# Moving the three boundary casts of a graph convolution by half a chunk

## The chip, the cores and the metric

The kernel runs on one core of one Trainium2 chip. Its metric is the device time of one launch in microseconds (us); the time of a kernel is the median of its runs. TensorE does matrix products, VectorE (DVE in the profile) elementwise work and reductions, ScalarE (ACT) activations and copies, GpSimd (POOL) elementwise work here, and SyncE (SP) issues transfers. Each engine works through its own list of instructions in order, and waits at a semaphore where the list says so.

## The reference, cut to what matters

Two graph layers over 6250 nodes and 200000 edges, each with a residual and a layer norm. The second one is what the change touches:

```python
gate = silu(edge_attr @ W1.T + b1) @ W2.T + b2
ei, ej = emb[atom_z[src]], emb[atom_z[dst]]
gate = gate + sum(ei * (ej @ adaptW.T), axis=-1, keepdims=True)
msg  = gate * h[dst] * (cw * node_mult[dst])[:, None]
agg  = segment_sum(msg, src, num_segments=N)
tot  = segment_sum(node_mult[dst], src, num_segments=N)
x    = h + agg / clip(tot, 1e-8)[:, None]        # then layer norm, gamma, beta
```

`h` has 48 features per node, an embedding `emb` has 32. `cw` is a cosine cutoff of the edge's length.

## The kernel before, in words

Earlier stages sort the edges by blocks of 128 nodes, so that the edges of one source block and one destination block lie in one tile of 128 slots, work out the gate of each edge, build an adjacency table and run five propagation steps. The change lies in the last large stage, the function `convolve`, which takes the span from about 3087 to 4110 us.

`convolve` walks over the 49 source blocks S. A source block is cut into four chunks of 13, 12, 12 and 12 destination blocks (`NCK` = 4, `CUT`); a chunk is called here by its place c0, c1, c2, c3, and chunks are numbered through (k in the code). Three source blocks stand written out in the body of a hardware loop: the first three before it, then the loop over 15 turns, then the last block by itself. So the loop jumps back 14 times.

For one chunk:

- VectorE compares the lane numbers of a chunk with the partition's index: `c_ohT`, one-hot matrices, by `spread` (L1498). It does so two chunks ahead.
- TensorE multiplies these with the source block's embeddings (L1653, into `cE`), and with the table of the destination nodes (L1662, into `cG`). At c0 a thirteenth destination block goes by L1656.
- ScalarE copies `cE` out of PSUM (L1603; it stands in the rows as `h_all`, whose space it shares).
- VectorE multiplies the two (L1544 and L1545, `c_pr`), sums (L1553, `c_ad`), makes a second set of one-hot matrices from the slots' source lanes (`sources`, L1514, `c_ohs`), and multiplies the sum with the edge's factor (L1556, `c_ac`).
- ScalarE adds this to the gate of each edge, 12 or 13 instructions L1587 (function `gate_and_adapt`).
- VectorE multiplies it with the destination's features (`messages`, L1524 and L1525, `c_msg`); this is done one chunk late, behind L1556 of the next chunk.
- GpSimd splits the messages into bf16 parts by two subtractions, L1463 and L1465.
- TensorE adds them up over the source lanes (`sums`, L1637, into `cO`), three chunks late. At c3 VectorE brings the finished block's sums out of PSUM (`take_sums`, L1531).

Once in a source block, the lane numbers of the block after next are prepared, and this is what the change concerns. VectorE's `take_ends` casts three strips of the loaded rows to bf16 (L1488 and L1489 write `c_ends`, L1491 writes `c_sl`) and then raises a semaphore. TensorE's `turn_lanes` waits for it in its chunk c3, behind L1662, and transposes `c_ends` (L1619, into the same PSUM bank `cE`). ScalarE's `copy_lanes` (L1578) waits in its chunk c3 for the transposition, behind L1603 and ahead of the twelve L1587 for chunk c2. SyncE stores the result and loads it again, spread over all partitions (L1416, L1426), and VectorE's `spread` uses it one source block later.

The order on each engine is the order in which `body` is written for that engine; there is no planner. The three lines the change speaks of:

```python
pe.wait_ge(s_ends, S + 1)                       # L1618, in turn_lanes
copy_lanes(it * UN + u + 2, False)              # L1605, ScalarE, chunk c3
gate_and_adapt(it, (k - 1) % (UN * NCK), i - 1) # L1607, right behind it
```

Of the kernel before, what the change touches and what calls it, by code (L numbers as in the profile page):

```python
# [54 lines left out]
def gnn(nc, x, src, dst, edge_attr, edge_weight, node_type, node_vec, W1, b1, W2, b2, emb, adaptW, gamma, beta, out):  # L55
# [11 lines left out]
    with ExitStack() as ctx:  # L67
# [1263 lines left out]
        def convolve(agg, dst_h, spare):  # L1331
# [6 lines left out]
            with ExitStack() as c:  # L1338
                tabp = sb("c_tabp", [P, NB, 3, WD], BF16, c)
                NCK, UN = 4, 3  # L1340
# [52 lines left out]
                def source_blocks(eng, body):  # L1393

                    for k in range(UN * NCK):
                        body(0, k, k, False)
                    with eng.Fori(1, TRI) as it:
                        for k in range(UN * NCK):
                            body(it, k, it * (UN * NCK) + k, False)
                    for k in range(NCK):  # L1400
                        body(TRI, k, TRI * (UN * NCK) + k, True)
# [3 lines left out]
                with nc.Block() as block:  # L1405
# [63 lines left out]
                    def _(dve):  # L1469
# [12 lines left out]
                        def take_ends(S, u, first, turn):  # L1482

                            dve.wait_ge(s_rows[u], turn * (16 * (ND // DG)) + 16 * (ND // DG))
                            if not first:
                                dve.wait_ge(s_LT, S)
                            e = lambda a, b: rows[:, u, a:b, H + 1:H + 3]
                            nc.vector.tensor_copy(ends[:, 0:2 * CUT[1]].rearrange("p (e j) -> p e j", e=2), e(0, CUT[1]).rearrange("p j e -> p e j"))  # L1488
                            nc.vector.tensor_copy(ends[:, 2 * CUT[1]:].rearrange("p (c e j) -> p c e j", e=2, j=CUT[2] - CUT[1]),  # L1489
                                                  e(CUT[1], NB).rearrange("p (c j) e -> p c e j", c=NCK - 1))  # L1490
                            nc.vector.tensor_copy(sl2[:, u, :, :], rows[:, u, 0:NB, H + 1:H + 2].to_broadcast([P, NB, 2])).then_inc(s_ends, 1)  # L1491

                        def spread(k, S_of):

                            c_ = k % NCK
                            n = wide(c_)
                            dve.wait_ge(s_lb[c_], S_of * 16 + 16)
                            nc.vector.tensor_scalar(ohT[:, k % 2, 0:2 * n, :].rearrange("p m e -> p (m e)"), lanes[:, c_, 0:2 * n * P], idx[:, :], None,  # L1498
                                                    ALU.is_equal).then_inc(s_ohT, 1)
# [8 lines left out]
                        def sources(it, k, i):  # L1508

                            u, c_ = k % (UN * NCK) // NCK, k % NCK  # L1510
                            n = wide(c_)
                            if started(it, k, NCK):
                                dve.wait_ge(s_O, i - (NCK - 1))
                            nc.vector.tensor_tensor(ohs[:, c_, 0:n, :].rearrange("p j (a t) -> p j a t", t=2), twos.unsqueeze(1).to_broadcast([P, n, P // 2, 2]),  # L1514
                                                    sl2[:, u, CUT[c_]:CUT[c_ + 1], :].unsqueeze(2).to_broadcast([P, n, P // 2, 2]), ALU.is_equal).then_inc(s_oh, 1)

                        def messages(it, k, i):

                            c_ = k % NCK
                            dve.wait_ge(s_gx, i + 1)  # L1520
                            if started(it, k, NCK):
                                dve.wait_ge(s_O, i - (NCK - 1))
                            if c_ == 0:
                                nc.vector.tensor_tensor(part(c_, 0)[:, 2 * QB, :], gx[:, k % 2, 2 * QB, :], es[:, k % 2, WQ:WQ + W1c], ALU.mult)  # L1524
                            nc.vector.tensor_tensor(banks(part(c_, 0)[:, 0:2 * QB, :]), banks(gx[:, k % 2, 0:2 * QB, :]),  # L1525
                                                    g_of(k)[:, :, :, 0:W1c], ALU.mult).then_inc(s_msg, 1)

                        def take_sums(S):

                            dve.wait_ge(s_O, S * NCK + NCK)  # L1530
                            nc.vector.tensor_reduce(agg[:, bass.ds(S, 1), :].rearrange("p o w -> p (o w)"),  # L1531
                                                    pO[:, 0:W3].rearrange("p (t w) -> p w t", w=W1c), AX, ALU.add).then_inc(s_agg, 1)

                        def body(it, k, i, last):
                            u, c_ = divmod(k, NCK)
                            S = it * UN + u
                            n = wide(c_)

                            dve.wait_ge(s_G, i + 1)
                            dve.wait_ge(s_es, i + 1)  # L1540
                            if started(it, k, 1):
                                dve.wait_ge(s_ad, i)
                            if c_ == 0:
                                nc.vector.tensor_tensor(pr[:, 2 * QB, :], es[:, k % 2, 2 * QB * G:WQ], es[:, k % 2, WQ + W1c:WQ + WD], ALU.mult)  # L1544
                            nc.vector.tensor_tensor(banks(pr[:, 0:2 * QB, :]), banks(es_of(k, 0, 2 * QB)), g_of(k)[:, :, :, W1c:WD],  # L1545
                                                    ALU.mult).then_inc(s_pr, 1)
                            if c_ == NCK - 1 and started(it, k, NCK):
                                take_sums(S - 1)
                            if not last or k + 2 < NCK:
                                k_a = k + 2  # L1550
                                spread(k_a, it * UN + k_a // NCK)
                            dve.wait_ge(s_pr, i + 1)
                            nc.vector.tensor_reduce(ad[:, k % 2, 0:n], pr[:, 0:n, :], AX, ALU.add).then_inc(s_ad, 1)  # L1553
                            sources(it, k, i)
                            dve.wait_ge(s_ad, i + 1)
                            nc.vector.tensor_tensor(ac[:, k % 2, 0:n], ad[:, k % 2, 0:n], rows[:, u, CUT[c_]:CUT[c_ + 1], H], ALU.mult).then_inc(s_ac, 1)  # L1556
                            if started(it, k, 1):
                                messages(it, (k - 1) % (UN * NCK), i - 1)
                            if c_ == NCK - 2 and not last:
                                take_ends(S + 2, (u + 2) % UN, False, it + (u + 2) // UN)  # L1560
                        source_blocks(dve, body)
                        messages(TRI, NCK - 1, ALL - 1)
                        take_sums(NB - 1)
# [472 lines left out]
```

## Time and profile before

| | us |
|---|---|
| median of three runs | 4178.65 |
| lowest and highest run | 4175.74, 4189.48 |
| the profiled execution's own time | 4189.48 |
| its span, first to last instruction | 4187.5 |

Over the whole span VectorE and TensorE are busy 65% each, GpSimd 57%, ScalarE 33%. The span is made of stages with different limits, so the stage of `convolve` has to be read by itself. In the rows below each line of a timeline has the start in us from the beginning of the span, the duration in us (of a merged group, from its first start to its last end), the engine, the line of the kernel, the operation, output and input tile, their shapes, how many instructions are merged, and in square brackets the idle time of the engine ahead of it with what ended it. VectorE's instructions overlap by some tenths of a microsecond, so the step from one start to the next is what an instruction costs there.

### The profile page before, as it was taken

Reading aid. Unit: us, or ns where it says so; the run is one execution under the profiler, and the core shown is the slowest. Engines: PE = TensorE matmul, PEld = TensorE weight load, DVE = VectorE, ACT = ScalarE, POOL = GpSimd, SP = SyncE. Lnnn points to the kernel's source line nnn. Section 1 sums busy time; section 2 is a strip of 40 time slices with the busy share of each in tenths; the row PEclk is TensorE's granted clock in tenths of the full one; section 3 lists DMA queues with packets and bytes.
Section 4 is the critical chain, followed back from the end, with each engine's and each line's share of the span. In section 5 each row is a group of like instructions: output and inputs, shape, how many; then the busy total and the mean of one; then the engine's idle time right before and its main releaser. Section 6 shows DMA issues by size and latency. Waiting matters only on the chain. (4 is left out here: it accounts for less than half of the span.)

```text
span 4187.5 us, 105568 instructions
## 1 busy us (share of the span) xinstructions
PE 2724.7 (65%) x35364; PEld 2317.5 (55%) x35364; DVE 2724.8 (65%) x5976; ACT 1370.5 (33%) x4059; POOL 2366.0 (57%) x2008
## 2 busy tenths in 40 slices
PE   0455555555656457777877777877737777777773
PEld 0344343344434246667766766766737777677673
DVE  3876676677667454544554454554478888888887
ACT  0443333333334211111110111111136666666662
POOL 1266776777667635555555555655545555555552
PEclk9975555555555578888998888988968788888886
DMA  4543343333342277777878778877646666666663
GB/s 178 185 154 125 124 157 121 139 139 140 139 127 90 84 267 285 285 280 283 294 277 296 273 270 299 293 274 288 234 163 225 213 222 215 214 219 214 218 221 96
DMA packets 228041, 871.37 MB, mean 208 GB/s; under 512 B 89156, under 2 KB 148420, under 8 KB 182787
## 3 DMA queue, kind: packets, MB, share of 16 engines
q1 hardware_dynamic: 166914, 728.89, 48.8%
q10 hardware_dynamic: 9696, 96.89, 5.8%
q0 software_dynamic: 51232, 42.56, 3.4%
q8 instruction: 171, 2.80, 0.3%
q14 instruction: 28, 0.22, 0.0%
HBM read 670.80 MB, written 197.52 MB: 207 GB/s over the span
## 5 line engine op out<-in xcount | busy, mean ns | idle before, releaser
L705 POOL DMA_INDIRECT slot_table<-w_pay,w_slot x1568 | 1773.3, 1131 | 1166.2 <-PEq L1217 509.6
L1219 PE MATMUL pL<-p_parts,p_adj 128*128 128x144 bf16 x12250 | 978.9, 242 | 350.8 <-issue 241.3
L1219 PEld LDWEIGHTS pL<-p_parts,p_adj 128*128 128x128 bf16 x12250 | 891.5, 106 | 433.2 <-issue 429.3
L1031 PE MATMUL pA<-ohk,ohb 128*128 128x98 bf16 x3200 | 359.1, 275 | 550.3 <-ACT adj L1067 370.1
L1031 PEld LDWEIGHTS pA<-ohk,ohb 128*128 128x128 bf16 x3200 | 257.5, 131 | 680.8 <-ACT adj L1067 430.4
L1587 ACT ACTIVATE h_all<-c_rows,c_ac 128x48 f32<-128x48 f32 x2401 | 561.1, 323 | 66.6 <-DVE c_ac L1556 66.6
L1067 ACT ACTIVATE adj<-pA 128x392 bf16<-128x392 f32 x800 | 368.5, 494 | 539.5 <-remote 297.1
L1463 POOL TENSOR_TENSOR c_msg<-c_msg 128x637 f32<-128x637 f32 x196 | 232.8, 1188 | 481.1 <-DVE c_msg L1525 481.1
L792 ACT ACTIVATE w_hid<-w_pH,b1c 96x512 f32<-96x512 f32 x196 | 133.7, 682 | 919.7 <-PE w_pH L740 487.9
L1662 PE MATMUL cG<-c_tabp,c_ohT 128*128 128x81 bf16 x7056 | 369.6, 222 | 4.2 <-DVE c_msg L1525 2.6
L1662 PEld LDWEIGHTS cG<-c_tabp,c_ohT 128*128 128x128 bf16 x7056 | 346.1, 112 | 5.2 <-DVE c_msg L1525 3.1
L1270 DVE TENSOR_REDUCE p_acc<-pL 128x144 f32<-128x432 f32 x100 | 53.3, 533 | 450.6 <-PE pL L1219 178.8
L1465 POOL TENSOR_TENSOR c_msg<-c_msg 128x637 f32<-128x637 f32 x196 | 325.7, 1662 | 15.4
L992 DVE TENSOR_TENSOR ohb<-io_k,pair_b 128x1024 bf16<-128x1024 bf16 x400 | 275.4, 688 | 68.7 <-DVE w_pay L896 17.7
L749 PE MATMUL w_pG<-w2T,w_hid 97*128 97x96 f32 x1568 | 292.4, 347 | 1.9 <-issue 1.7
L1653 PE MATMUL cE<-c_cur,c_ohT 128*128 128x32 bf16 x7203 | 216.4, 180 | 118.1 <-ACT h_all L1603 70.3
L740 PE MATMUL w_pH<-w_attrT,w1T 80*96 80x512 f32 x392 | 292.0, 838 | 0.0
L1653 PEld LDWEIGHTS cE<-c_cur,c_ohT 128*128 128x128 bf16 x7203 | 207.3, 99 | 130.6 <-issue 130.4
L1637 PE MATMUL cO<-c_msg,c_ohs 128*128 128x147 bf16 x2401 | 224.8, 249 | 76.0 <-POOL c_msg L1465 52.1
L749 PEld LDWEIGHTS w_pG<-w2T,w_hid 97*128 97x128 f32 x1568 | 266.8, 256 | 2.8 <-issue 2.8
L1514 DVE TENSOR_TENSOR c_ohs<-c_iob,c_sl 128x1664 bf16<-128x1664 bf16 x196 | 266.8, 1361 | 0.0
L1498 DVE TENSOR_SCALAR c_ohT<-c_lanes,c_idx 128x3328 bf16<-128x3328 bf16 x196 | 246.9, 1260 | 7.0 <-DMA c_lanes<-lane_table 7.0
(277 smaller groups left out, 3266.5 us busy)
## 6 DMA issues: line engine op xcount, KB each, us to landing
p_adj<-adj_table SPq DMA_DIRECT2D x250, 1568.0 KB
c_lanes<-lane_table SPq DMA_DIRECT2D x150, 768.0 KB, 6.7
adj_table<-adj ACTq DMA_DIRECT2D x50, 1568.0 KB
c_rows<-slot_table SPq DMA_DIRECT2D x255, 255.0 KB, 3.9
slot_table<-zero SPq DMA_DIRECT2D x42, 1249.5 KB
c_lanes<-lane_table SPq DMA_DIRECT2D x50, 832.0 KB
w_attr<-in_edge_attr_dram SPq DMA_DIRECT2D x49, 640.0 KB
slot_table<-w_pay,w_slot POOLq DMA_INDIRECT x1568
```

Of the source, the lines that this page charges most:

```text
L705: pool.indirect_dma_start(slotT, bass.IndirectOffsetOnAxis(ap=slot[:, t:t + 1], axis=0), pay[:, t, :], None, bounds_check=SLOTS - 1, oob_i ...
L740: nc.tensor.matmul(pH[0:2 * H, 0:n * P], w1T2[:, :], attrT[:, 0:n, :].rearrange("r t e -> r (t e)")).then_inc(s_h, 1)
L749: x_ = nc.tensor.matmul(pG[:, q % 2, i * 2 * H:(i + 1) * 2 * H], hid[:, i, :], w2T2[:, :])
L992: nc.vector.tensor_tensor(ohb[:, b % OB, :, :].rearrange("p q (a t) -> p q a t", t=2), twos(P), pair_b[:, at, :].unsqueeze(2).to_broadcast ...
L1031: m = nc.tensor.matmul(pA[:, n % 2, j * KG:(j + 1) * KG], ohb[:, b % OB, g * (PT // 2) + j, :], ohk[:, b % OB, g * (PT // 2) + j, :])
L1067: nc.scalar.activation(adj[:, u, :, n * PT:(n + 1) * PT].rearrange("p s (j d) -> p s j d", d=GR), pA[:, n % 2, 0:PT // 2 * KG].rearrange(" ...
L1219: x_ = nc.tensor.matmul(pL[:, half, o * H3:(o + 1) * H3], adj[:, q, n * P:(n + 1) * P], parts[:, n, :, :].rearrange("p t f -> p (t f)"), s ...
L1465: nc.gpsimd.tensor_tensor(part(c_, 2), part(c_, 1), upper[:, c_, 1, 0:n, :], ALU.subtract).then_inc(s_r2, 1)
L1514: nc.vector.tensor_tensor(ohs[:, c_, 0:n, :].rearrange("p j (a t) -> p j a t", t=2), twos.unsqueeze(1).to_broadcast([P, n, P // 2, 2]), sl ...
L1587: x_ = nc.scalar.activation(gx[:, k % 2, j, 0:H], rows[:, u, CUT[c_] + j, 0:H], ACT.Identity, bias=ac[:, k % 2, j:j + 1])
L1653: m = nc.tensor.matmul(pE[:, j * G:(j + 1) * G], ohT[:, k % 2, j, :], cur[:, u, t, :], start=t == 0, stop=t == 2)
L1662: m = nc.tensor.matmul(g_at(k, j), ohT[:, k % 2, n + j, :], tabp[:, CUT[c_] + j, t, :], start=t == 0, stop=t == 2)
```

## The change

On VectorE, `take_ends` is issued at another place. Before, it stood at the end of chunk c2, behind that chunk's `messages`. Now it stands inside chunk c3, between the sum L1553 and the one-hot matrices L1514. It is given the same source block, buffer and counts. The other engines' programs are the same, instruction by instruction. Behind the change the line numbers of what follows in the body move by two (L1556 is then L1558).

```diff
                             dve.wait_ge(s_pr, i + 1)
                             nc.vector.tensor_reduce(ad[:, k % 2, 0:n], pr[:, 0:n, :], AX, ALU.add).then_inc(s_ad, 1)
+                            if c_ == NCK - 1 and not last:
+                                take_ends(S + 2, (u + 2) % UN, False, it + (u + 2) // UN)
                             sources(it, k, i)
                             dve.wait_ge(s_ad, i + 1)
                             nc.vector.tensor_tensor(ac[:, k % 2, 0:n], ad[:, k % 2, 0:n], rows[:, u, CUT[c_]:CUT[c_ + 1], H], ALU.mult).then_inc(s_ac, 1)
                             if started(it, k, 1):
                                 messages(it, (k - 1) % (UN * NCK), i - 1)
-                            if c_ == NCK - 2 and not last:
-                                take_ends(S + 2, (u + 2) % UN, False, it + (u + 2) // UN)
```

On VectorE, from the end of chunk c2 of the first source block, before; the first row is `messages` for chunk c1, and rows 4 to 10 are chunk c3:

```order
L1525 TENSOR_TENSOR c_msg<-h_all,cG 128x588
L1488 CAST c_ends<-c_rows 128x26
L1489 CAST c_ends<-c_rows 128x72
L1491 CAST c_sl<-c_rows 128x98
L1545 TENSOR_TENSOR c_pr<-h_all,cG 128x384
L1498 TENSOR_SCALAR c_ohT<-c_lanes,c_idx 128x3072
L1553 TENSOR_REDUCE c_ad<-c_pr 128x12
L1514 TENSOR_TENSOR c_ohs<-c_iob,c_sl 128x1536
L1556 TENSOR_TENSOR c_ac<-c_ad,c_rows 128x12
L1525 TENSOR_TENSOR c_msg<-h_all,cG 128x588
```

and the same stretch of the changed kernel:

```order
L1525 TENSOR_TENSOR c_msg<-h_all,cG 128x588
L1545 TENSOR_TENSOR c_pr<-h_all,cG 128x384
L1498 TENSOR_SCALAR c_ohT<-c_lanes,c_idx 128x3072
L1553 TENSOR_REDUCE c_ad<-c_pr 128x12
L1488 CAST c_ends<-c_rows 128x26
L1489 CAST c_ends<-c_rows 128x72
L1491 CAST c_sl<-c_rows 128x98
L1514 TENSOR_TENSOR c_ohs<-c_iob,c_sl 128x1536
L1558 TENSOR_TENSOR c_ac<-c_ad,c_rows 128x12
L1525 TENSOR_TENSOR c_msg<-h_all,cG 128x588
```

The three casts have gone behind L1545, L1498 and L1553; all else keeps its order. From the second source block on the sum L1531 stands between L1545 and L1498, and the casts have gone behind that as well.

## Rows read from the trace of the kernel before

**Rows 1.** Busy time by engine, mean TensorE clock (1.00 is 2.4 GHz) and DMA, three stretches

```profile
3113.00:4101.00 988.00, 732.07 (x16219) 699.34 (x16217) 852.98 (x1413) 634.53 (x2596) 538.65 (x377) 0.83 0.63 219
3424.98:3429.32 4.34, 3.82 (x95) 3.71 (x96) 4.17 (x7) 3.95 (x17) 2.60 (x3) 1.00 0.15 51
3444.89:3451.12 6.23, 5.80 (x94) 5.64 (x95) 4.23 (x7) 5.39 (x23) 4.34 (x4) 0.50 0.41 133
```

**Rows 2.** Waits, 3113 to 4101 us: who for whom, us in total, times, longest

```profile
DVE c_pr L1544 <- PE cG L1662: 100.7, 46, 5.0
...
PE cE L1619 <- DVE c_sl L1491: 75.4, 47, 2.3
```

**Rows 3.** Timeline of chunk c3 of one source block, at the full clock

```profile
3424.39 0.18 DVE L1488 CAST c_ends<-c_rows 128x26 bf16<-128x26 f32 x1
...
3424.55 1.17 POOL L1463 TENSOR_TENSOR c_msg<-c_msg 128x588 f32<-128x588 f32 x1 [1.66 <-DVE c_msg L1525]
3424.69 0.24 DVE L1491 CAST c_sl<-c_rows 128x98 bf16<-128x98 f32 x1
3424.85 0.54 DVE L1545 TENSOR_TENSOR c_pr<-h_all,cG 128x384 f32<-128x384 f32 x1
...
3424.98 0.26 PE L1619 MATMUL cE<-ident_b,c_ends 128*98 128x128 bf16 x1 [1.15 <-DVE c_sl L1491]
...
3425.37 0.28 ACT L1578 ACTIVATE c_lanesT<-cE 98x128 bf16<-98x128 bf16 x1 [2.16 <-PE cE L1619]
3425.53 1.01 DVE L1498 TENSOR_SCALAR c_ohT<-c_lanes,c_idx 128x3072 bf16<-128x3072 bf16 x1
3425.54 2.81 ACT L1587 ACTIVATE h_all<-c_rows,c_ac 128x48 f32<-128x48 f32 x12
...
3425.76 1.07 PE L1637 MATMUL cO<-c_msg,c_ohs 128*128 128x147 bf16 x13 [0.52 <-DVE n_agg L1531]
3425.80 1.77 POOL L1465 TENSOR_TENSOR c_msg<-c_msg 128x588 f32<-128x588 f32 x1
...
3426.46 0.54 DVE L1553 TENSOR_REDUCE c_ad<-c_pr 128x12 f32<-128x384 f32 x1
...
3426.92 1.46 DVE L1514 TENSOR_TENSOR c_ohs<-c_iob,c_sl 128x1536 bf16<-128x1536 bf16 x1
...
3427.76 1.56 PE L1662 MATMUL cG<-c_tabp,c_ohT 128*128 128x81 bf16 x36
...
3428.39 0.75 DVE L1525 TENSOR_TENSOR c_msg<-h_all,cG 128x588 f32<-128x588 f32 x1
...
3429.23 1.17 POOL L1463 TENSOR_TENSOR c_msg<-c_msg 128x588 f32<-128x588 f32 x1 [1.66 <-DVE c_msg L1525]
3429.36 1.08 DVE L1544 TENSOR_TENSOR c_pr<-h_all 128x32 f32<-128x32 f32 x1 [0.21 <-PE cG L1662]
```

**Rows 4.** Timeline, the start of the chunk c0 that follows it

```profile
3430.47 1.17 POOL L1465 TENSOR_TENSOR c_msg<-c_msg 128x588 f32<-128x588 f32 x1
3430.83 1.63 DVE L1498 TENSOR_SCALAR c_ohT<-c_lanes,c_idx 128x3072 bf16<-128x3072 bf16 x1
...
3432.38 0.57 DVE L1553 TENSOR_REDUCE c_ad<-c_pr 128x13 f32<-128x416 f32 x1
```

**Rows 5.** Timeline, VectorE in the next source block's c0, TensorE at half clock

```profile
3451.16 0.50 DVE L1544 TENSOR_TENSOR c_pr<-h_all 128x32 f32<-128x32 f32 x1 [2.04 <-PE cG L1662]
...
3452.98 0.57 DVE L1553 TENSOR_REDUCE c_ad<-c_pr 128x13 f32<-128x416 f32 x1
```

**Rows 6.** Timeline at one jump of the loop

```profile
3407.21 1.22 PE L1653 MATMUL cE<-c_cur,c_ohT 128*128 128x32 bf16 x39 [3.10 <-issue]
...
3410.96 0.20 DVE L1544 TENSOR_TENSOR c_pr<-h_all 128x32 f32<-128x32 f32 x1 [4.64 <-PE cG L1662]
```

**Rows 7.** Timeline, TensorE in the first source block, which has no sum L1531

```profile
3112.24 0.23 PE L1619 MATMUL cE<-ident_b,c_ends 128*98 128x128 bf16 x1 [1.52 <-DVE c_sl L1491]
...
3112.36 1.07 PE L1637 MATMUL cO<-c_msg,c_ohs 128*128 128x147 bf16 x13
```

## The prediction, made before the changed kernel ran

> **What bounds the kernel now.** I read the busy shares first. Over the stage `convolve` VectorE is busy 853 of 988 us, TensorE 732, GpSimd 539 [rows 1], so VectorE is nearest to a bound and has some 135 us of gaps. Next the list of waits, for where these gaps are: 100.7 us, in 46 waits of up to 5.0, lie ahead of L1544, the first instruction of chunk c0, and end with TensorE's L1662. TensorE in turn waits 75.4 us, 47 times, at the transposition L1619 for the casts that end with L1491 [rows 2]. So once in a source block TensorE is ahead of VectorE at the casts, and VectorE is behind TensorE a little later: the casts stand at the head of a chain that comes back to VectorE. The timeline of one chunk c3 shows it [rows 3]. L1491 starts at 3424.69, the transposition at 3424.98 (0.29 later), ScalarE's copy L1578 at 3425.37 (0.39 later), the twelve L1587 of chunk c2 at 3425.54 (0.17 later) for 2.81 us, to 3428.35. VectorE's `messages` L1525, which need them, start at 3428.39. VectorE needs those 3.5 us too, for the instructions from L1545 to L1514, so that this second branch of the chain costs nothing now, but has no slack at all.
>
> **What the change moves.** No instruction is added or taken out; 48 sets of three casts go back in VectorE's order. The step from L1488 to L1545 is 0.46 us (3424.39 to 3424.85), and this is all that the work ahead gains. What the casts now have ahead of them took from L1545 at 3424.85 to L1553 at 3426.46, and L1553's own step to L1514, 0.46: in all 2.07 us [rows 3].
>
> It is more, I think, for one reason. L1498 would start at 3425.07 and not 3425.53, and GpSimd's L1463 runs from 3424.55 to 3425.72. In chunk c0 L1498 starts inside L1465, which ends at 3431.64; it took 1.63 us instead of 1.01, and L1553 came 0.74 us behind GpSimd's end [rows 3, 4]. By the same step L1553 comes at 3425.72 + 0.74 = 3426.46 here, just where it is now: the 0.46 us gained are lost to GpSimd. Then the casts start at 3426.92 and not 3424.39, 2.53 us later. L1514 starts 0.46 late, at 3427.38, but it is held by L1465 until 3427.57 anyway (it takes 1.46 now, and the 0.46 come out of that), so VectorE still stands at L1525 at 3428.39. I take 2.53; the bounds are 2.07 (L1498 not held) and 2.53.
>
> The Trainium skill, page "SBUF — State Buffer", section "Who interferes with whom", says that VectorE and GpSimd share a pair of ports as an exclusive lock, which `tensor_scalar` in its fast modes can take: L1498 is one, and the trace agrees, 1.63 against 1.01 us. The same section lists `cast` among those that can take it, and then the casts, now issued under L1465, would wait for it. The row speaks against that: L1491 ran in 0.24 us at 3424.69, inside L1463 [rows 3]. It is a rival below.
>
> **What the later casts cost, block by block.** TensorE's list has the transposition ahead of L1637 and of the next chunk c0, ScalarE's list has the copy L1578 ahead of the twelve L1587. Both stand and wait. The transposition starts at 3427.51, the twelve L1587 at 3428.07, and L1525 at 3430.92 instead of 3428.39: a new wait of 2.53 us on VectorE, ahead of L1525, 48 times.
>
> Some of it can be hidden where VectorE waits afterwards anyway. What is late next?
>
> - TensorE: the wait for L1531 ahead of L1637 (0.52 us) goes, since L1531 now comes before the casts. L1637 started 0.78 us behind the transposition [rows 3]; where there is no L1531, it was 0.12 [rows 7]. So TensorE's chain comes 2.53 - 0.66 = 1.87 us later, not 2.53. The product L1662 ended at 3429.32, 4.34 behind the transposition; now 3.68 behind, 3431.19.
> - GpSimd: L1463 and L1465 start behind L1525, take 1.17 each, and end 3.25 us behind L1525's start (3428.39 to 3431.64). VectorE's L1498 of chunk c0 cannot pass them, so L1553 comes 0.74 later, 3.99 behind L1525's start [rows 3, 4]. This chain moves by the whole 2.53.
>
> At full clock GpSimd's chain ends last: L1662 is there at 3431.19, L1525 ends at 3431.67. The half-clock block: the transposition was at 3444.89, where the third stretch of rows 1 begins, L1662 ended 6.23 behind it, and L1553 came 8.09 behind it [rows 1, 5]. Afterwards L1662 ends 6.23 - 0.66 = 5.57 behind it, GpSimd's pair runs from 4.25 to 6.67 (L1525 starts 3.41 behind the transposition, as at 3428.39), L1544 is held until 6.67 (as at 3451.16, where it took 0.50 [rows 5]) and L1553, 1.36 behind that, comes at 8.03: later by 2.53 - 0.06 = 2.47. So I take 2.53 for all blocks without a loop jump.
>
> The 14 blocks ahead of a jump are different: TensorE stands 3.10 us at the jump, VectorE waits 4.64 us for L1662, and GpSimd has long finished [rows 6]. There only TensorE's 1.87 us count. VectorE's own jump is hidden by the 4.64 us, of which 0.66 go; I cost it at nothing, and it costs what exceeds the 3.98 left.
>
> Sum: 34 x 2.53 + 14 x 1.87 = 86 + 26 = 112 us.
>
> **The clock.** TensorE is granted 0.83 on average, a mix of its two levels, 0.50 (1.2 GHz) and 1.00 (2.4 GHz); the chain from the transposition to L1662's end took 4.34 us at clock 1.00 and 6.23 at 0.50 [rows 1]. The idle time ahead of the transposition grows from 1.15 us [rows 3] by 2.53, so the low level will fall on this chain more often. If it always does, L1553 comes 8.03 instead of 7.40 behind the transposition in 34 blocks, 21 us; and at a jump, where waits of 4.64 can only grow toward the longest, 5.0 [rows 2, 6], 14 x 0.4 = 6 us. That is 27 us at most. I take a fifth, the value nearest to the present average: 5 us. Nothing below: more idle time gives no reason for a higher clock.
>
> Forecast: 112 + 5 = 117 us. The profiled execution took 4189.48 us, its span 4187.5 and 2 us around it; that gives 4306. That execution was the slowest of three, 11 us over the median, and the change does not touch what made it so; on the median of 4178.65 it is 4296 us, and this is the number I give. Bounds by the steps above: with 2.07 and 1.41 instead of 2.53 and 1.87, 34 x 2.07 + 14 x 1.41 = 90 us, 4269; with half clock always, 139 us, 4318.
>
> **Lanes and transfers.** The lanes' store and loads on SyncE start 2.5 us later too. They are used one source block, some 20 us, later (988 us over 48 blocks), so I cost this at nothing; if a load came late, L1498 would show a wait for a DMA. The casts wait for loaded rows as well, and a later place makes that wait only easier.
>
> **Rivals.**
>
> 1. *Half clock on the chain in every block.* For it: more idle time ahead of the transposition. Against it: after the jumps' long gaps the average is still 0.83 [rows 1]. 139 us, 4318.
> 2. *The casts are held by GpSimd.* At 3426.92 they stand under L1465, which by its 1.17 us ends at 3427.57; 0.65 us x 48 = 31 on top, 148 us, 4327. Against it: the 0.24 of L1491 [rows 3]. This is what the page's list of operations would give.
> 3. *The waits that are there absorb it.* VectorE waits 100.7 us for L1662. Fourteen jumps of 4.6 are 64 of it, the rest is 1.1 a block. If L1662 did not move, the jumps would cost nothing and the other 34 blocks 2.53 - 1.14 = 1.39: 47 us, 4226. Against it: L1662 stands behind the transposition in TensorE's list.
> 4. *Faster.* The casts leave VectorE's way between L1525 and L1545, 0.46 us, and the wait of 0.52 for L1531 goes. If nobody missed the casts, VectorE would gain 0.46 x 48 = 22 us: 4157. It decides at ScalarE: L1525 must not wait for L1587, so L1578 would have to have 2.53 us to spare. It has 0.04 (3428.35 to 3428.39) [rows 3].
> 5. *No difference*, the move hidden altogether or undone by something I don't see. VectorE's list has moved as the diff says; 4179.
>
> **How the numbers follow.** Forecast 0.75, rival 1 0.12, rival 2 0.03, rival 3 0.06, rival 4 0.02, rival 5 0.02. About 0.3% (13 us) is what a measurement of this kernel can tell from no change. All but the last two are slower by more: slower 0.96, same 0.02, faster 0.02. The range runs from just under the forecast's lower bound, 4262, to just over the second rival, 4328; outside lie rivals 3 to 5.
>
> **What would show it.** In the profile after: a wait of about 2.5 us ahead of L1525 for ScalarE's L1587, some 48 times, 120 us in all, that is absent now; TensorE's wait ahead of L1619 up from 75 to near 200 us, and its wait for L1531 gone; VectorE's wait for L1662 down, to between 14 x 4 = 56 and 80 us; L1498 in chunk c3 at about 1.5 us, not 1.0; casts of unchanged length; L1553 of chunk c3 2.07 us behind its L1545, not 1.61 (3424.85 to 3426.46 now [rows 3]). Wrong would be a stage that is longer by under 80 us, casts that last over 0.5 us (rival 2), or L1525 without a wait (rivals 3 to 5).

## The result and the profile after

The changed kernel took 4323.39 us, median of four runs (4311.28 to 4325.89), against 4182.78 for the kernel before on the same chip: a ratio of 1.0338, 95% interval 1.0307 to 1.0369, some 141 us more. Forecast were 117 us more, 4296, with a range up to 4328. The profiled execution of the changed kernel was shorter than this median, 4289.53 us with a span of 4287.8. The stages ahead of `convolve` account for that: its first transposition L1619 started at 3052.0 us, against 3087.5 in the trace of before. They vary from one execution to the next, so from here on I compare the stage by itself, from the first to the last of the 50 transpositions:

| kernel | first L1619 | last L1619 | stretch, us |
|---|---|---|---|
| before | 3087.5 | 4098.0 | 1010.5 |
| after | 3052.0 | 4198.0 | 1146.0 |
| after, another chip (run after_again) | 3082.0 | 4229.1 | 1147.1 |

The stage is 135.5 us longer. The list of waits of the changed kernel, 3078 to 4201 us (who waited for whom, us in total, times, longest):

```profile
ACT c_lanesT L1578 <- PE cE L1619: 253.0, 48, 5.7
PE cE L1619 <- DVE c_sl L1491: 220.7, 48, 5.3
...
DVE c_msg L1525 <- ACT h_all L1587: 120.6, 47, 2.6
...
DVE c_pr L1544 <- PE cG L1662: 87.9, 47, 4.2
```

The third row is the new wait, 2.57 us in 47 blocks; it was in no row before. TensorE's wait for the casts went from 75.4 to 220.7, and VectorE's wait for L1662 fell only from 100.7 to 87.9 [rows 2]: the waits that were there did not absorb the new one. The forecast had L1662's wait at 56 to 80 us; the reason for the 87.9 is given with the clock, further down. The wait for L1531 ahead of L1637 is gone. The timeline of one chunk c3 after the change, to compare with [rows 3]:

```profile
3383.47 0.54 DVE L1545 TENSOR_TENSOR c_pr<-h_all,cG 128x384 f32<-128x384 f32 x1
3383.63 1.17 POOL L1463 TENSOR_TENSOR c_msg<-c_msg 128x588 f32<-128x588 f32 x1 [1.66 <-DVE c_msg L1525]
3383.93 0.30 DVE L1531 TENSOR_REDUCE n_agg<-cO 128x147 f32 x1
3384.16 1.46 DVE L1498 TENSOR_SCALAR c_ohT<-c_lanes,c_idx 128x3072 bf16<-128x3072 bf16 x1
3384.88 1.76 POOL L1465 TENSOR_TENSOR c_msg<-c_msg 128x588 f32<-128x588 f32 x1
3385.53 0.54 DVE L1553 TENSOR_REDUCE c_ad<-c_pr 128x12 f32<-128x384 f32 x1
3386.00 0.68 DVE L1488 CAST c_ends<-c_rows 128x26 bf16<-128x26 f32 x1
3386.60 0.28 DVE L1489 CAST c_ends<-c_rows 128x72 bf16<-128x72 f32 x1
3386.80 0.24 DVE L1491 CAST c_sl<-c_rows 128x98 bf16<-128x98 f32 x1
3386.96 0.94 DVE L1514 TENSOR_TENSOR c_ohs<-c_iob,c_sl 128x1536 bf16<-128x1536 bf16 x1
...
3387.10 0.34 PE L1619 MATMUL cE<-ident_b,c_ends 128*98 128x128 bf16 x1 [5.27 <-DVE c_sl L1491]
...
3387.23 1.81 PE L1637 MATMUL cO<-c_msg,c_ohs 128*128 128x147 bf16 x13
3387.56 0.28 ACT L1578 ACTIVATE c_lanesT<-cE 98x128 bf16<-98x128 bf16 x1 [5.26 <-PE cE L1619]
3387.73 2.80 ACT L1587 ACTIVATE h_all<-c_rows,c_ac 128x48 f32<-128x48 f32 x12
3387.83 0.17 DVE L1558 TENSOR_TENSOR c_ac<-c_ad,c_rows 128x12 f32<-128x12 f32 x1
...
3390.56 0.77 DVE L1525 TENSOR_TENSOR c_msg<-h_all,cG 128x588 f32<-128x588 f32 x1 [2.56 <-ACT h_all L1587]
```

The reader sees the forecast chain: L1491, transposition, L1578, the twelve L1587, L1525, each behind the other. L1498 takes 1.46 us, not 1.01, as forecast. L1553 comes 2.06 behind L1545, not 1.61. What was not in the sum is L1488. It takes 0.68 us, where it took 0.18 [rows 3], and it ends (3386.68) as L1465 does (3386.64). So it is in all 48 blocks: 0.68 us each, with an end 0.04 us behind GpSimd's.

The source blocks can be sorted by whether the loop jumps between them. The 50 transpositions make 49 steps. The first two belong to the start (the first is 1.15 us long in nearly every kernel, and in the second no sums L1637 run yet) and are left out here; the mean over the other 47, of all profiled kernels:

| kernel | 14 steps with a jump, us | 33 others, us | stretch, us |
|---|---|---|---|
| before | 22.90 | 20.16 | 1010.5 |
| after | 25.25 | 23.18 | 1146.0 |
| after_again | 25.22 | 23.22 | 1147.1 |
| after_swap | 25.17 | 22.32 | 1116.8 |
| after_reduce | 24.58 | 22.75 | 1121.9 |
| mid | 23.50 | 21.29 | 1057.3 |
| before_swap | 22.80 | 20.37 | 1015.7 |
| before_nopool | 21.38 | 17.25 | 892.8 |
| after_nopool | 22.59 | 19.49 | 985.4 |
| early | 22.59 | 19.83 | 993.6 |
| early_sums | 22.06 | 19.72 | 981.8 |
| early_sums2 | 20.68 | 19.63 | 960.6 |

The change costs 2.35 us at a jump and 3.02 elsewhere. The forecast had 1.87 and 2.53: both are short by 0.48 and 0.49, about the 0.50 us that L1488 lost.

### The profile page after: what moved, and what is told of

Same layout as the page of the kernel before. It is cut to its first block and busy times, and to the rows that moved or that the text cites. A ratio compares the mean times of both kernels' runs of the same rounds, so it can differ in the third digit from the quotient of the medians.

```text
span 4287.8 us, 105568 instructions
## 1 busy us (share of the span) xinstructions
PE 2739.1 (64%) x35364; PEld 2335.0 (54%) x35364; DVE 2747.3 (64%) x5976; ACT 1372.9 (32%) x4059; POOL 2377.7 (55%) x2008
## 5 line engine op out<-in xcount | busy, mean ns | idle before, releaser
L1587 ACT ACTIVATE h_all<-c_rows,c_ac 128x48 f32<-128x48 f32 x2401 | 561.0, 323 | 70.4 <-DVE c_ac L1558 70.4
L1463 POOL TENSOR_TENSOR c_msg<-c_msg 128x637 f32<-128x637 f32 x196 | 232.7, 1187 | 617.9 <-DVE c_msg L1525 617.9
L1662 PE MATMUL cG<-c_tabp,c_ohT 128*128 128x81 bf16 x7056 | 376.2, 224 | 3.2 <-issue 1.6
L1662 PEld LDWEIGHTS cG<-c_tabp,c_ohT 128*128 128x128 bf16 x7056 | 353.2, 114 | 4.5 <-DVE c_msg L1525 2.2
L1465 POOL TENSOR_TENSOR c_msg<-c_msg 128x637 f32<-128x637 f32 x196 | 324.6, 1656 | 15.4
L1637 PE MATMUL cO<-c_msg,c_ohs 128*128 128x147 bf16 x2401 | 244.5, 262 | 55.6 <-POOL c_msg L1465 54.3
L1498 DVE TENSOR_SCALAR c_ohT<-c_lanes,c_idx 128x3328 bf16<-128x3328 bf16 x196 | 271.9, 1387 | 6.8 <-DMA c_lanes<-lane_table 6.8
L1514 DVE TENSOR_TENSOR c_ohs<-c_iob,c_sl 128x1664 bf16<-128x1664 bf16 x196 | 241.7, 1233 | 0.0
```

The lines of the kernel that those rows point to most:

```text
L1465: nc.gpsimd.tensor_tensor(part(c_, 2), part(c_, 1), upper[:, c_, 1, 0:n, :], ALU.subtract).then_inc(s_r2, 1)
L1587: x_ = nc.scalar.activation(gx[:, k % 2, j, 0:H], rows[:, u, CUT[c_] + j, 0:H], ACT.Identity, bias=ac[:, k % 2, j:j + 1])
L1662: m = nc.tensor.matmul(g_at(k, j), ohT[:, k % 2, n + j, :], tabp[:, CUT[c_] + j, t, :], start=t == 0, stop=t == 2)
```

## Experiments

**Which engine carries the late casts back to VectorE.** ScalarE's two calls of chunk c3 are exchanged:

```diff
-                            if c_ == NCK - 1 and not last:
-                                copy_lanes(it * UN + u + 2, False)
                             if started(it, k, 1):
                                 gate_and_adapt(it, (k - 1) % (UN * NCK), i - 1)
+                            if c_ == NCK - 1 and not last:
+                                copy_lanes(it * UN + u + 2, False)
```

In the changed kernel:

> The changed kernel, with ScalarE's copy L1578 of the lanes put behind the twelve additions L1587 of chunk c2 instead of ahead of them, so that VectorE's messages no longer stand behind the late transposition. Measure: the stretch from the first to the last transposition L1619, 1010.5 us before and 1146.0 after the change. Theory (both branches are late, and TensorE's chain by itself carries most): VectorE's wait ahead of L1525 goes (115 us to under 10), but L1544 then waits for L1662 some 8.2 us behind the old place of the transposition, so that about 0.8 us come back in each of the 34 blocks without a jump and nothing at the 14 jumps: 27 us, a stretch near 1119. Rival (ScalarE's branch alone costs the time): the stretch falls to between 1010 and 1035.

Measured: a stretch of 1116.8 us, 1119 expected. The waits, 3086 to 4179 us:

```profile
PE cE L1619 <- DVE c_sl L1491: 227.0, 48, 5.4
...
DVE c_pr L1544 <- PE cG L1662: 211.6, 47, 6.9
...
ACT c_lanesT L1578 <- PE cE L1619: 88.0, 48, 1.8
```

The wait of 120.6 us ahead of L1525 is gone from the list, and VectorE's wait for L1662 has grown from 87.9 to 211.6. Only 29 us came back: 0.86 in each block without a jump and 0.08 at a jump. So two chains hang on the casts, ScalarE's and TensorE's, and TensorE's alone keeps most of the cost: 1116.8 us are 101 more than its control below. ScalarE's chain alone was not run; what the two runs show of it is the 29 us that it adds to the other. Whole time: 4266.91 against 4157.87 of the kernel before, ratio 1.0267 (1.0241 to 1.0294).

The same exchange in the kernel before is the control:

> The kernel before, with ScalarE's copy L1578 behind the twelve L1587 of chunk c2, as in after_swap: the control for it. Theory (VectorE comes to L1525 no earlier than the messages' inputs do now, by 0.04 us): no difference, a stretch of 1008 to 1013 us. Rival (the order on ScalarE is worth time by itself): 20 us or more either way, and then after_swap has to be read against this run.

Measured: 1015.7 us, 2.7 above the expected band and 5.2 above the kernel before, in one execution. The 29 us of after_swap are not an effect of ScalarE's order by itself: here that order brought nothing back.

**Why the first cast takes 0.68 us.** In the changed kernel:

```diff
-    nc.vector.tensor_copy(ends[:, 0:2 * CUT[1]].rearrange("p (e j) -> p e j", e=2), e(0, CUT[1]).rearrange("p j e -> p e j"))
+    with nc.allow_low_precision(reason='a sum of one element'):
+        nc.vector.tensor_reduce(ends[:, 0:2 * CUT[1]].rearrange("p (e j) -> p e j", e=2), e(0, CUT[1]).rearrange("p j e -> p e j").unsqueeze(3), AX, ALU.add)
```

> The changed kernel, with the first cast L1488 made by a sum over one element (tensor_reduce) instead of a copy; same input, output and place. L1488 took 0.18 us before the change and 0.68 after it, and ended with GpSimd's L1465. Theory (the copy is held by GpSimd for the ports they share, and a reduction is not): L1488 takes about 0.2 us, transpositions come 0.5 us earlier, 48 x 0.5 = 24 us come back, a stretch between transpositions of about 1122 us instead of 1146. Rival (anything that stands behind L1553 starts late there, or the rows' data are slow to read): the time stays at 1146 and L1488 at near 0.7 us.

Measured: 1121.9 us, 24.1 less than after the change, as expected. All instructions on the first strip and on the second in this kernel (a line is added, so L1488 is L1489 here; duration ns min/median/max):

```profile
L1489 DVE TENSOR_REDUCE c_ends<-c_rows x50: 181/185/201, 3056.7 to 4178.6; 128x26 bf16<-128x26 f32 x50
L1490 DVE CAST c_ends<-c_rows x50: 272/276/283, 3056.8 to 4178.7; 128x72 bf16<-128x72 f32 x50
```

Same data, same place, 0.185 instead of 0.680 us. So it is neither the place nor the data: this copy is held here and the reduction is not. That GpSimd is what holds it is shown by its end, which follows L1465's, and by after_nopool below, where the copy takes 0.18 us at the same place. The two other casts now start inside L1465 themselves, with at least 0.3 us of it to come, 48 times each, and are not held: L1490 takes 0.28 us at most and L1492 0.24. Whole time 4264.81, ratio 1.0267 (1.0241 to 1.0292).

**A smaller step back.** In the kernel before, the casts are moved only behind L1545:

```diff
+                            if c_ == NCK - 1 and not last:
+                                take_ends(S + 2, (u + 2) % UN, False, it + (u + 2) // UN)
                             if c_ == NCK - 1 and started(it, k, NCK):
                                 take_sums(S - 1)
...
-                            if c_ == NCK - 2 and not last:
-                                take_ends(S + 2, (u + 2) % UN, False, it + (u + 2) // UN)
```

> The kernel before, with the three casts moved only a little: from the end of chunk c2 to between L1545 and L1531 of chunk c3, ahead of L1498. Theory with GpSimd's hold: L1488 starts under L1463 and is held until its end, the transposition comes 1.3 us late, L1498 then falls under L1465; 34 x 1.29 + 14 x 0.83 = 56 us, a stretch of 1067 us against 1010.5. Rival without a hold: the casts are late by L1545's 0.46 us alone, 48 x 0.46 = 22 us at most, 1033 us.

Measured: 1057.3 us, 47 more than before, and 4202.58 us, ratio 1.0119 (1.0090 to 1.0147). The rival's 22 us at most is out. My 56 was too high by 9: the blocks without a jump cost 1.13 us each and not 1.29, those with one 0.60 and not 0.83. The trace shows both parts of it: the transposition comes 1.19 us later behind the messages of c1 (2.46 against 1.28) and not 1.29, and at the jumps L1553 of c0 follows the transposition 0.59 us sooner than before (9.79 against 10.38), where I had counted 0.46. The timeline of mid shows the hold once more, L1463 ending at 3404.68 and L1488 at 3404.72:

```profile
3403.51 1.17 POOL L1463 TENSOR_TENSOR c_msg<-c_msg 128x588 f32<-128x588 f32 x1 [1.66 <-DVE c_msg L1525]
3403.82 0.90 DVE L1488 CAST c_ends<-c_rows 128x26 bf16<-128x26 f32 x1
...
3405.14 0.26 PE L1619 MATMUL cE<-ident_b,c_ends 128*98 128x128 bf16 x1 [2.35 <-DVE c_sl L1491]
```

**GpSimd taken away.** In both kernels its two subtractions are cut to one destination block of a chunk:

```diff
-    nc.gpsimd.tensor_tensor(part(c_, 1), part(c_, 0), upper[:, c_, 0, 0:n, :], ALU.subtract) ...
+    nc.gpsimd.tensor_tensor(part(c_, 1)[:, 0:1, :], part(c_, 0)[:, 0:1, :], upper[:, c_, 0, 0:1, :], ALU.subtract) ...
```

(and L1465 in the same way; the tile of the messages is set to 1.0 once, at the start of the stage). Both kernels thus leave out the lower parts of most messages and sum constants in their place; the instructions of the other engines stay.

> The kernel before, with GpSimd's two subtractions L1463 and L1465 cut to one destination block of a chunk instead of 12 or 13, so that GpSimd hardly uses the ports it shares with VectorE; the lower two parts of the messages of the other destination blocks are then constants. It is the base for the run after_nopool. Theory: L1498 takes 1.0 us in every chunk and L1544 0.2, and the stretch from the first to the last transposition is shorter than 1010.5 us.

> The changed kernel with the same cut of GpSimd's two subtractions as in before_nopool (the lower two parts of most messages are constants). Theory (of the 3.02 us by which the transposition came late, 0.46 + 0.5 are GpSimd's hold of L1498 and of L1488, and GpSimd's pair makes VectorE pay the whole delay in the blocks without a jump): L1488 takes 0.18 us, the transposition comes 2.07 us late, not 3.02, the wait ahead of L1525 is 2.0 us, and the change costs 34 x 1.6 + 14 x 1.41 = 74 us against before_nopool, not the 135 us (1010.5 to 1146.0) that it costs with GpSimd at work. Rival (GpSimd has no part in it): the difference between the two stretches stays at 135 us.

Measured, in one execution of each: 892.8 and 985.4 us, a difference of 92.6. It is between the two theories' 74 and 135, nearer to the first. VectorE's parts came out as expected; the stretch of after_nopool (L1489 is the first cast, L1499 the one-hot matrices, L1526 the messages):

```profile
3406.58 1.01 DVE L1499 TENSOR_SCALAR c_ohT<-c_lanes,c_idx 128x3072 bf16<-128x3072 bf16 x1
3407.50 0.55 DVE L1554 TENSOR_REDUCE c_ad<-c_pr 128x12 f32<-128x384 f32 x1
3407.97 0.18 DVE L1489 CAST c_ends<-c_rows 128x26 bf16<-128x26 f32 x1
...
3412.03 0.77 DVE L1526 TENSOR_TENSOR c_msg<-h_all,cG 128x588 f32<-128x588 f32 x1 [2.57 <-ACT h_all L1588]
```

L1499 takes 1.01 us and the cast 0.18, and the transposition comes 2.06 us late (3.34 us behind the messages of c1, where it was 1.28), not 3.02. The wait ahead of the messages is 119.3 us in 47 blocks, 2.54 each, and not the 2.0 I expected, but in before_nopool the same wait was already there with 19.8 us, 0.42 a block; the difference of 2.12 is the delay of the casts.

The step costs 2.24 us without a jump, where I had 1.6, and 1.21 at one, where I had 1.41. The blocks without a jump were the miss. That TensorE's chain sets the end there was right: in both kernels VectorE waits in each of these blocks for L1663, and L1554 of c0 then starts 1.50 us behind L1545. But this chain comes 2.26 us later and not 1.41. It starts 2.06 later; it gains 0.63 us, as expected, since it no longer waits for L1532; and it loses 0.84 to a lower clock. In the 5.2 us behind the transposition the granted clock of these 33 blocks is 0.60 on average, where it is 0.83 in before_nopool, and the thirteen L1638 take 1.70 us instead of 1.25, L1663 takes 2.23 instead of 1.91 (means):

```profile
3051.50:3944.30 892.80, 693.78 (x16465) 669.64 (x16465) 733.34 (x1437) 639.28 (x2617) 133.22 (x380) 0.89 0.71 249
```

```profile
3057.90:4043.30 985.40, 716.86 (x16465) 697.55 (x16465) 734.66 (x1441) 639.91 (x2617) 139.63 (x380) 0.84 0.64 226
```

(The columns are those of [rows 1]; the first row is before_nopool, the second after_nopool.) What it shows for the change: 43 of its 135 us are there only with GpSimd at work, and 92 are there without it. Of these 92, an estimate of 33 x 0.84 = 28 us is the lower clock, which costs nothing in the full kernel, as GpSimd's pair ends later there.

**The casts earlier than before.** In the kernel before:

```diff
+                            if c_ == NCK - 2 and not last:
+                                take_ends(S + 2, (u + 2) % UN, False, it + (u + 2) // UN)
                             dve.wait_ge(s_G, i + 1)
...
-                            if c_ == NCK - 2 and not last:
-                                take_ends(S + 2, (u + 2) % UN, False, it + (u + 2) // UN)
```

> The kernel before, with the three casts moved forward: to the start of chunk c2, into the gap of 0.7 us in which VectorE waits ahead of L1545 for ScalarE. Theory (VectorE is paced by GpSimd's pair L1463, L1465 in chunk c3, so that the 0.46 us of the casts buy nothing on it, and only TensorE's chain gains where it is waited for, at the jumps and the half-clock blocks): 14 x 0.46 + a few = 8 us, a stretch of about 1002 us, not to be told from no change in the whole time. Rival (VectorE's own 0.46 us count in each block): 22 us, 988. Second rival (the rows have not landed so early): L1488 waits for a DMA, and the kernel is slower.

Measured: 993.6 us, 17 less than before, between the theory's 8 and the rival's 22 and nearer to the rival; whole time 4141.99 against 4157.87, ratio 0.9973 (0.9948 to 0.9997). L1498 of chunk c3 is held again and takes 1.45 us, so that the 0.46 us gained ahead of it are lost, but a block without a jump still gains 0.33 us.

VectorE's instructions, summed over the 47 steps from start to next start, show where. In chunk c3 the casts' 21.5 us are gone and L1498 costs 20.7 more, so VectorE's own time bought nothing, and the rival is out. In chunk c2 the casts and two new waits ahead of them and of L1547 take 46 us, where a gap of 34.2 was. The gain is at L1546 (L1544 of before): the wait for L1662 is 23.0 us shorter, 7.6 of it at the jumps and 15.4 in the other blocks, and the instruction itself is held 8.2 us less; all else together costs 5 us more, which makes the 15 us that these steps gain. So the theory's cause is the one that the trace shows, TensorE's chain, and its size was the miss, in the blocks without a jump.

The second rival had a share in the cost: in 15 of 50 blocks L1488 waits for the rows, 3.9 us in all, and in 11 of these it then starts inside a subtraction of GpSimd's and takes up to 1.27 us. What is new is TensorE's wait for L1531: 81.1 us, 47 times, where it was 22.9 in the kernel before.

That wait points to the next step, L1531 ahead of L1545 of chunk c3, and one further, to behind the casts in chunk c2:

```diff
                             if c_ == NCK - 2 and not last:
                                 take_ends(S + 2, (u + 2) % UN, False, it + (u + 2) // UN)
+                            if c_ == NCK - 1 and started(it, k, NCK):     # early_sums; NCK - 2 in early_sums2
+                                take_sums(S - 1)
...
-                            if c_ == NCK - 1 and started(it, k, NCK):
-                                take_sums(S - 1)
```

> The run early, with the sum L1531 also moved forward, from behind L1545 of chunk c3 to ahead of it. In the run early TensorE waited 81 us, 47 times, for L1531 ahead of L1637, while L1498 and VectorE's other work went on. Theory (TensorE's chain from the transposition to L1662 decides only where VectorE waits for it, at the jumps and at half clock): the wait of 81 us goes, L1662 comes 1.7 us earlier, 14 x 1.7 = 24 us at the jumps, a stretch near 970 us against 993.6, and a whole time some 40 us under the kernel before. Rival (TensorE then runs into another wait, for L1578 or the one-hot matrices): no change against 993.6.

Measured: 981.8 us, 12 less than early and not 24. The wait for L1531 did not go: it fell from 81.1 to 60.8 us, since VectorE reaches chunk c3 only after TensorE has transposed. That step of the expectation was wrong. Whole time 4127.44 against 4155.53, ratio 0.9924 (0.9896 to 0.9953).

> The run early_sums, with the sum L1531 moved on to the start of chunk c2, behind the casts. In early_sums TensorE still waited 60.8 us, 47 times, for L1531. Theory (the rest of the gap ahead of chunk c2's L1545 takes it in, and TensorE then starts L1637 right behind the transposition, 1.3 us earlier, which counts at the 14 jumps): a stretch of about 965 us against 981.8, and some 15 us off the whole time. Rival (the sums of the block before are done too late for it, or its 0.22 us no longer fit the gap, so VectorE pays in every block): 980 us or more.

Measured: 960.6 us (965 expected), 50 less than before; 4134.43 against 4191.58, ratio 0.9859 (0.9835 to 0.9882). It is the fastest of the kernels that do the whole work. The waits, 3100 to 4045 us (L1548 here is L1544 of before):

```profile
DVE c_pr L1548 <- PE cG L1662: 30.0, 14, 2.7
...
DVE c_ends L1488 <- DMA c_rows<-slot_table: 11.1, 19, 1.9
```

VectorE waits for L1662 at the 14 jumps alone, 2.1 us each, where it waited 100.7 us in 46 blocks [rows 2]. The steps with a jump are 2.23 us shorter than before, the others 0.52. The second row is the limit to moving the casts further forward: in 19 blocks the rows have not landed. The wait itself is the smaller part of the cost, as the next lines of a timeline show:

```profile
3318.61 1.03 DVE L1488 CAST c_ends<-c_rows 128x26 bf16<-128x26 f32 x1 [0.34 <-DMA c_rows<-slot_table]
...
3339.42 0.17 DVE L1488 CAST c_ends<-c_rows 128x26 bf16<-128x26 f32 x1
```

A cast that has waited can start inside one of GpSimd's subtractions and is then held to its end. In 20 blocks L1488 took 0.42 to 1.28 us instead of 0.18, 16.3 us in all, and each of the 20 had waited for the rows, one of them for 0.09 us only. The reduction of after_reduce in its place was not tried here.

**Does the stage repeat?**

> The changed kernel unchanged, beside the kernel before, to see how far its own stretch from the first to the last transposition repeats. Theory (the stretch is set by the chain and only the stages before it vary from one execution to the next): 1146 us within 3, and 128 to 155 us over the kernel before in the whole time. Rival (the stretch varies like the whole): off by 10 us or more.

Measured: a stretch of 1147.1 us against 1146.0, and 4319.82 against 4191.58 in the whole, 128 us more, ratio 1.0301 (1.0272 to 1.0331). The stage repeats to 0.1% on another chip, while its first transposition was at 3082.0 and not 3052.0. That is why a step of 10 us can be read from the stretch and not from the whole time. Only the changed kernel was profiled twice, though, and a difference of 5 us, as before_swap's, is not told from scatter.

## Why the prediction came out as it did

It was in range, and the direction and the chain that it described came out. But by its own list of signs one of its rivals came true beside the forecast, the casts that last over 0.5 us (rival 2, at a chance of 0.03), and the result lay in the range because the range had been drawn to just over that rival's 4327; the other rival's 4318 would have been passed. That was luck and not the forecast's working. The change costs 20% more than forecast (141 against 117 in the whole; 135.5 against 112 for the stage without the clock).

- *What bounds, and the chain of two branches.* Right. The wait of 2.53 us ahead of L1525 was measured at 2.57, and after_swap shows that TensorE's branch by itself keeps three quarters of the cost (101 of 135.5 us).
- *The casts come 2.53 us late.* This is the term that was mis-sized: 3.02 us. Two parts of it held, the 2.07 us of instructions (after_nopool shows them alone) and the 0.46 of L1498 behind L1463. Missing were 0.49 us for L1488, held behind L1465, which the forecast's sum put at nothing. I had put this down as a rival at a chance of 0.03 and 31 us, because L1491 ran in 0.24 us inside L1463 before the change [rows 3]. That row was read wrongly: it speaks of L1491, not of L1488. Of the three casts L1488 is the one that is held, and before the change it started at 3424.39, 0.16 us before L1463, so that the rows of before could not show it. With 0.49 x 48 = 24 us it makes 112 + 24 = 136, against 135.5 measured. The rival's 0.65 us was too high, as the cast reads 0.18 us by itself and only the rest is added.
- *1.87 us at a jump, 2.53 elsewhere.* The difference between them, 0.66, is TensorE's wait for L1531 that goes away; measured, 3.02 - 2.35 = 0.67. Right. GpSimd's pair set the end of the blocks without a jump, as forecast: L1553 of c0 came 7.57 us behind the transposition on average, 7.56 before. In 27 of the 33 it came 7.35 to 7.52 us behind it; in six it came 8.0 to 8.1 behind it, since L1544 had started inside L1465 and was held to its end (in ten blocks before).
- *The clock, 5 us.* The granted clock fell from 0.83 to 0.78 over the stage (rows below), and from 0.73 to 0.58 in the 5.2 us behind the transposition, on average over the blocks without a jump. The thirteen L1637 after it ran 1.81 us in all but the first three blocks (1.76 at half clock and 1.07 at full before). So the low level did fall on this chain more often, as the prediction said, and TensorE lost there what it gained at L1531: L1662 ended 5.17 us behind the transposition on average, 5.19 before. That is why VectorE's wait for L1662 stayed at 87.9 us and did not come under 80. It cost no time in the sum, since GpSimd's pair and the loop's jump ended later. The 5 us were too many, and hid as much of what was missing at L1488. Where nothing covers it, as in after_nopool, a like drop (0.83 to 0.60) cost 0.84 us a block.
- *Lanes, rows, transfers at nothing.* Right, no new wait for a DMA.
- *Rivals.* The half clock came on nearly every L1637, its 27 us did not. Absorption was ruled out by L1544's wait, still 87.9 us. "Faster" fell with L1525's wait.

The stage of before and of after, in the columns of [rows 1], the first row of before's trace, the second of after's:

```profile
3087.49:4098.01 1010.52, 742.79 (x16464) 709.63 (x16464) 865.06 (x1437) 640.81 (x2617) 540.55 (x379) 0.83 0.64 220
```

```profile
3052.00:4198.00 1146.00, 763.31 (x16464) 735.61 (x16464) 893.07 (x1441) 640.08 (x2617) 541.85 (x380) 0.78 0.56 194
```

VectorE's busy time rose by 28 us, of which 24 are the 48 casts at half a microsecond more, which are waiting, and not work; the rest of the 135.5 us is idle time.

The Trainium skill, page "SBUF — State Buffer", section "Who interferes with whom", lists `cast` among the operations that can take the ports shared with GpSimd, and says of `tensor_reduce` on trn2 that it never contends. Both are borne out here, by 0.68 against 0.185 us for the same data. The page "VectorE: DVE Perf Modes", section "What auto-detection actually checks", makes the use of both ports hang on the outermost dimensions of source and destination, even or equal. L1488 has 2 x 13 elements in the source and one run of 26 in the destination, L1491 49 x 2 and a run of 98, which would set them apart. The traces agree so far: L1488 was held wherever it started inside a subtraction, and L1491 ran there in 0.24 us, in the kernel before and in after_reduce (L1492 there). No run here changed a shape to test it, so that the shapes are the reason is not shown.

Open is what ScalarE's chain would cost alone, what of the shapes lets one cast pass and holds the other, and what early_sums2 would gain by a reduction in place of L1488.

## What to carry to other kernels

An instruction that other engines wait for in order is priced by what stands behind their waits, not by its own length: 0.46 us of casts, whose end came 3.02 us later, cost 3.02 us in each block without a jump and 2.35 at a jump, and moving them and a reduction forward into an idle gap gave 50 us. When a small copy is moved on VectorE, look at what GpSimd runs at the new place, for that very instruction and not for its neighbour; this holds for a move forward too, where a short wait for data can push the copy under GpSimd. Where whole times scatter by 0.3% or more, read the stage from the trace, between two instructions that every version has.

## What was not expected of the hardware

- GpSimd's two subtractions cost this stage 118 us, 1010.5 against 892.8 with them cut, though GpSimd is busy only 54% of it. Over 47 steps VectorE's L1514 cost 76 us less without them, L1498 45 and L1544 14, and 19 of that came back as a wait ahead of the messages; L1488 is held only after the change. I had taken GpSimd's share as a pace for one step, not as a ninth of the stage.
- The 26-element copy, 0.18 us by itself, took 0.90 us in mid and up to 1.28 us in early_sums2, as it ended 0.04 us behind a subtraction of GpSimd's each time it was held. A reduction of the same 26 elements took 0.20 us at most, 50 times.
